# A two-layer vision transformer tower: another written-out job order for the first attention, and the value bias folded into the output bias once

## The edit

TensorE no longer adds the bias of the values in each image (two matmuls against a tile of ones). The setup multiplies the bias by the output weights in six matmuls and adds the product to `bo`, which the residual already adds. The tile of ones goes. For the first attention the lists of all engines but SP are written in another order; image offsets of many jobs change by one as the lists now begin at another place.

```diff
+    B = pb("B", [P, 512], F32)
+    bvh, bvl, W = out_bias
+    wh, wl, bo = W["wh"], W["wl"], W["bo"]
+    ocol = slice(2 * NG * P + E, 2 * NG * P + 2 * E)
...
             nc.vector.tensor_tensor(addend[:, :, :], pos[:, :, :], tokb[:, :, :], ALU.add)
+            dve.wait_ge(bias_done, 1)
+            nc.vector.tensor_tensor(bo[:, :], bo[:, :], B[:, 0:E], ALU.add)
+
+        @block.tensor
+        def _(pe):
+            pe.wait_ge(lo_done, len(loads))
+            for n, (b, tile, w) in enumerate([(bvh, 0, wh), (bvh, 1, wh), (bvl, 0, wh), (bvl, 1, wh), (bvh, 0, wl),
+                                              (bvh, 1, wl)]):
+                ins = nc.tensor.matmul(B[:, 0:E], b[:, tile, :], w[:, tile, ocol], start=n == 0, stop=n == 5)
+            ins.then_inc(bias_done, 1)
...
 ORDER = {
     0: {
-        "PE": ("pv2-1 max0+1 v+0 max2+1 div0-1 div1-1 sc0+0 max5+1 tok1+2 max1+1 sc1+0 tok0+2 oT-1 max3+1 pv0+0 "
-               "sc2+0 max4+1 oproj-1 xT+2 neg+1 pv1+0 kq4+2 kq5+2 kq0+2 kq2+2 kq3+2 kq1+2"),
-        "ACT": ("phigh+2 oc2-1 vc+0 ex0+0 ex1+0 os-1 oc0+0 ex2+0 xs+2 oc1+0 high4+2 high5+2 high0+2 high2+2 high3+2 "
-                "high1+2"),
-        "DVE": ("maxr1+1 tokr1+2 tokr0+2 maxr3+1 maxr4+1 rr-1 qm+1 st-1 spread-1 low4+2 low5+2 low0+2 low2+2 low3+2 "
-                "low1+2 maxr0+2 maxr2+2 dv0+0 dv1+0 maxr5+2"),
-        "POOL": ("plow+2 osplit-1 xsplit+2 xres+1 keys+1 norm-1"),
+        "PE": ("pv1-1 kq0+1 kq2+1 kq3+1 kq4+1 kq1+1 pv2-1 max0+1 kq5+1 sc0+0 max1+1 div1-1 div0-1 v+0 max5+1 sc1+0 "
+               "tok0+2 max3+1 tok1+2 oT-1 max2+1 sc2+0 pv0+0 max4+1 oproj-1 xT+2 neg+1"),
+        "ACT": ("xs+1 oc1-1 high0+1 high2+1 high3+1 high4+1 high1+1 phigh+2 high5+1 oc2-1 ex0+0 vc+0 ex1+0 os-1 oc0+0 "
+                "ex2+0"),
+        "DVE": ("low0+1 low2+1 low3+1 low4+1 low1+1 maxr0+1 low5+1 maxr1+1 dv1-1 dv0-1 maxr5+1 tokr0+2 maxr3+1 "
+                "tokr1+2 maxr2+1 maxr4+1 rr-1 qm+1 st-1 spread-1"),
+        "POOL": ("plow+2 osplit-1 keys+1 xsplit+2 xres+1 norm-1"),
         "SP": ("load+2 store-1"),
     },
...
-            def values(out, xv, tiles, bias):
+            def values(out, xv, tiles):
                 for tt, (t0, m) in enumerate(tiles):
-                    ins = tokens_by_weights(out[0:m, tt * E:tt * E + E], xv, slice(t0, t0 + m), vcol, tt == 0, not bias)
-                    if bias:
-                        ins = nc.tensor.matmul(out[0:m, tt * E:tt * E + E], ones2[:, 0:m], W["bv2"][:, 0, :],
-                                               start=False, stop=True, skip_group_check=True)
+                    ins = tokens_by_weights(out[0:m, tt * E:tt * E + E], xv, slice(t0, t0 + m), vcol, tt == 0, True)
                 return ins
```

More of the change, by code:

```diff
@@ L68, in run_steps, with setup @@
         body(t, t % 2, t + 1 < n, t < n, True)
-def setup(nc, loads_all, consts_d, masks, ident, ident16, sem, sb, sums, scratch, fill_d, tokens):
+def setup(nc, loads_all, consts_d, masks, ident, ident16, sem, sb, pb, sums, out_bias, scratch, fill_d, tokens):
     loads = [x for x in loads_all if x[1].dtype == F16]
@@ L77, in setup @@
     hi_done, lo_done, const_done = sem("hi_done"), sem("lo_done"), sem("const_done")
-    padded = sem("padded")
+    padded, bias_done = sem("padded"), sem("bias_done")
+    B = pb("B", [P, 512], F32)
+    bvh, bvl, W = out_bias
+    wh, wl, bo = W["wh"], W["wl"], W["bo"]
+    ocol = slice(2 * NG * P + E, 2 * NG * P + 2 * E)
     with nc.Block() as block:
@@ L172, in attention @@
     patches = [sb(n_(f"patch{i}"), [P, KD, NT], F32) for i in range(2)] if L0 else None
-    ones2 = sb(n_("ones2"), [P, P], F16) if L0 else None
     ph = sb(n_("ph"), [P, KD, NT], F16) if L0 else None
@@ L422, in _ @@
                     weights_by_tokens(F[:, 1 + g, 0:NSC], xs[1], kcol(g), NSC).then_inc(ctx_pe, 1)
-                values(F[:, 0, :], xs[1], token_tiles(NSC), False).then_inc(ctx_pe, 1)
+                values(F[:, 0, :], xs[1], token_tiles(NSC)).then_inc(ctx_pe, 1)
                 pe.wait_ge(ctx_act, 5)
@@ L514, in body @@
                     pe.wait_ge(done["xs"], nth("xs", 0, img))
-                    ins = values(out, xs[k], qtiles, L0)
+                    ins = values(out, xs[k], qtiles)
                 elif kind == "max":
@@ L726, in _ @@
                 pool.memset(x[:, :, :], 0.0)
-            if L0:
-                pool.tensor_scalar(ones2[:, :], ident[:, :], 0.0, masks[:, C_ROW01:C_ROW01 + 1], ALU.mult, ALU.add)
             pool.memset(rstd[:, :], 0.0).then_inc(const_ready, 1)
@@ L1748, in single @@
             return t
[L1750 to L1754, removed]
         wa = []
@@ L1761, in vit_tower @@
             w["bqk"] = single(f"bqk{n}", a[f"bqk{n}"], [P, 2 * NG])
-            if n == 0:
-                w["bv2"] = two_rows("bv0", a["bv0"], [P, 1, E])
             w["bo"] = single(f"bo{n}", a[f"bo{n}"], [P, E])
             wa.append(w)
+        bvh, bvl = halves("bv0", a["bv0"], [P, 2, P])
         wa[0]["wth"], wa[0]["wtl"] = halves("wtok", a["wtok"], [P, KD, E])
@@ L1795, in phase @@
                 f(sem, sb, pb, *args)
-        phase(lambda sem, sb, pb: setup(nc, loads, a["consts"], masks, ident, ident16, sem, sb,
-                                        (pos, tokb, wa[0]["addend"]), scratch, a["pos"], NB * NT))
+        phase(lambda sem, sb, pb: setup(nc, loads, a["consts"], masks, ident, ident16, sem, sb, pb,
+                                        (pos, tokb, wa[0]["addend"]), (bvh, bvl, wa[0]), scratch, a["pos"], NB * NT))
         phase(lambda sem, sb, pb: attention(nc, 0, NB, None, scratch[0], wa[0], masks, ident, ident16, None,
@@ L1853, in lay_out @@
     d["sc"] = sc
[L1855 to L1858, removed]
     w1 = f["L0_ffn_W1"].transpose(1, 0, 2).reshape(E, NEXP * KD * P)
@@ L1865, in lay_out @@
     d["b1_1"] = f["L1_ffn_b1"].reshape(KD, P).T
-    d["bv0"] = two_rows(bq[None, 2 * E:])
+    bv = np.zeros((P, 2, P), np.float32)
+    bv[:, 0], bv[:EB, 1] = bq[2 * E:2 * E + EA, None], bq[2 * E + EA:, None]
+    d["bv0"] = bv
     d["b2_0"] = np.broadcast_to(f["L0_ffn_b2"], (P, NEXP, E))
```

## What the kernel has to compute

```python
qkv = x @ W_qkv + b_qkv
q, k, v = jnp.split(qkv, 3, axis=-1)          # each to (B, 12, N, 16)
attn = jax.nn.softmax(jnp.einsum('bhnd,bhmd->bhnm', q, k) * SCALE, axis=-1)
out = jnp.einsum('bhnm,bhmd->bhnd', attn, v)
out = out.transpose(0, 2, 1, 3).reshape(B, N, C)
h = _layernorm(h + out @ W_out + b_out)
```

## Baseline

| What | us |
|---|---|
| median of three runs (lowest, highest) | 3470.93 (3469.05, 3471.44) |
| the profiled execution's own time, its span | 3467.32, 3465.5 |
| PE busy in the span (TensorE matmul) | 3027.3 (87%) |
| DVE busy (VectorE) | 2422.3 (70%) |
| ACT busy (ScalarE) | 2166.8 (63%) |
| POOL busy (GpSimd) | 1763.0 (51%) |
| first attention, 100 to 800 us: PE, DVE, ACT, POOL busy | 689.72, 549.75, 502.48, 472.79 |

### Its profile

The page is one execution under the profiler, slowest core; times in us unless marked ns, Lnnn a source line. Parts: engine busy times, 40 slices in busy tenths (PEclk is TensorE's granted clock), DMA queues, the critical chain, the costliest instruction groups (busy, mean ns, idle before and its releaser), DMA issues. The chain is left out here.

```text
span 3465.5 us, 117972 instructions
## 1 busy us (share of the span) xinstructions
PE 3027.3 (87%) x42770; PEld 2282.7 (66%) x42771; DVE 2422.3 (70%) x5813; ACT 2166.8 (63%) x3891; POOL 1763.0 (51%) x2405
## 2 busy tenths in 40 slices
PE   5999999999996869998688888888888888688887
PEld 4777777777766857776466666666666666466665
DVE  3777777777764546666577777777777777466666
ACT  3777777777762246665366666666666666566665
POOL 2666666666655712222355555555555555444454
PEclk9999999999995589999799999999999999899999
DMA  2111111111116632222000000000000000011111
GB/s 80 49 49 52 45 51 52 44 52 52 44 33 203 205 85 70 68 72 69 12 22 17 16 16 18 19 16 16 16 20 16 16 16 20 20 41 41 48 41 45
DMA packets 170906, 162.16 MB, mean 47 GB/s; under 512 B 57726, under 2 KB 153057, under 8 KB 170689
## 3 DMA queue, kind: packets, MB, share of 16 engines
q1 hardware_dynamic: 143198, 134.91, 13.3%
q0 software_dynamic: 14992, 25.98, 2.4%
q10 hardware_dynamic: 12627, 0.05, 0.2%
HBM read 101.78 MB, written 59.13 MB: 46 GB/s over the span
## 5 line engine op out<-in xcount | busy, mean ns | idle before, releaser
L675 DVE TENSOR_REDUCE a_nmax<-a_F 69x2 f16<-69x786 f32 (+3 forms) x1152 | 1104.6, 979 | 352.8 <-PE a_F L485 200.7
L583 ACT ACTIVATE a_p<-a_S 128x788 f32<-128x788 f32 (+2 forms) x1152 | 884.9, 821 | 243.9 <-PE a_S L441 236.2
L395 PE MATMUL a_F<-a_xs,sb_attn_hi 128*128 128x197 f16 x2313 | 419.7, 266 | 12.3 <-DVE a_nmax L675 5.4
L736 POOL TENSOR_TENSOR a_settle<-a_settle 1x1 f32<-1x1 f32 x577 | 106.5, 185 | 634.7 <-DVE a_otok L689 253.5
L456 PE MATMUL a_F<-a_p,a_v 128*32 128x197 f32 (+1 forms) x6144 | 361.1, 351 | 0.2 <-DVE a_xtok L642 0.2
L395 PE MATMUL a_F<-a_xs,sb_attn_lo 128*128 128x197 f16 x1542 | 354.1, 264 | 0.0
L485 PE MATMUL a_F<-a_kq 32*128 32x197 f16 (+1 forms) x1536 | 210.3, 269 | 92.9 <-DVE a_nmax L675 62.0
L395 PEld LDWEIGHTS a_F<-a_xs,sb_attn_hi 128*128 128x128 f16 x2313 | 234.0, 103 | 67.4 <-issue 30.3
L809 POOL TENSOR_SCALAR a_h<-a_r,a_mv,a_rstd 128x192 f32<-128x192 f32 (+1 forms) x256 | 256.4, 1002 | 0.1
L797 POOL TENSOR_TENSOR a_xres<-a_xtok,sb_bo 128x384 f32<-128x384 f32 x128 | 128.5, 1004 | 246.3 <-DVE a_r L696 246.3
L485 PEld LDWEIGHTS a_F<-a_kq 32*128 32x128 f16 (+1 forms) x1536 | 82.1, 99 | 254.2 <-DVE a_nmax L675 134.8
(11 more groups left out here) (245 smaller groups left out, 8735.3 us busy)
## 6 DMA issues: line engine op xcount, KB each, us to landing
a_patch<-xp SPq DMA_DIRECT2D x64, 591.0 KB, 3.8
x_xtok<-grouped SPq DMA_DIRECT2D x36, 384.0 KB
h<-a_h SPq DMA_DIRECT2D x128, 96.0 KB
grouped<-x_h SPq DMA_DIRECT2D x36, 288.0 KB, 2.3
rt_xtok<-h SPq DMA_DIRECT2D x33, 288.0 KB, 4.2
f_xtok<-h SPq DMA_DIRECT2D x33, 288.0 KB, 3.0
out<-f_h SPq DMA_DIRECT2D x33, 288.0 KB, 2.4
rt_raw<-w SPq DMA_DIRECT2D x18, 384.0 KB, 4.1
```

Source lines behind the costliest of these rows:

```text
L395: ins = nc.tensor.matmul(out, l, rr, start=n == 0, stop=n == len(pairs) - 1, skip_group_check=True)
L583: ins = nc.scalar.activation(probs[(k * U + idx) % SETS][kt][0:m, :, :], S[0:m, :, kt * NT:kt * NT + NT], ACT.Exp, scale=scale)
L675: ins = nc.vector.tensor_reduce(out=dst, in_=src, op=ALU.max, axis=AX.X, negate=True)
```

## Expected

TensorE, busy 394.07 of 400 us, was taken to set the first attention's pace. The terms -11 - 13 + 13 + 2 gave about -9, taken as -12 since waits partly hide each other: 3459 us, range 3438 to 3477.

## Measured

About level: a run takes 0.3% more time than it did.

The changed kernel took 3481.02 us (median of nine runs, 3476.45 to 3488.01), the kernel before 3469.53 us (nine runs, 3467.16 to 3476.62). The ratio is 1.003 with a 95% interval of 1.002 to 1.0039: slower by 0.3%, some 11 us, where 3459 us was forecast.

A forecast was written before the change was run, and what follows sets the result against it.

The forecast's parts named there:

- What leaves TensorE's stream is gained nearly whole: First attention, TensorE: removing two bias matmuls per image saves 0.17 us per image, 11 us for 64 images.
- max1 behind kq5 and sc0 keeps about the same distance, and the gap stays: First attention, TensorE: the shift matmul's existing wait for VectorE's 0.99 us reduction stays unchanged in the new order.
- The wait of the token matmuls for the split of the patches: First attention, TensorE: the new order removes their wait for the patches' low half, about 0.2 us per image, 13 us.
- The feared wait of div1 for ScalarE's copy: First attention: div1 waits for copy oc2, now behind phigh and high5, some 0.2 us per image, 13 us back.
- The way to the slower side that was named: First attention: phigh, high5, oc2, div1 cost 0.5 us per image and delay ex0; 32 us against 24 gained, about 3481 us.
- The setup, estimated at 2 us: Setup before the image loop: six matmuls, a larger load and an extra addition cost perhaps 2 us once.

## Afterwards

### Why the prediction was wrong

Times per image are mean distances between the starts of GpSimd's split job `plow`, which runs once per image. The jobs `max0` to `max5` each fill two PSUM banks that VectorE then reduces to a maximum, and a job that reuses a bank waits for that reduction.

**The main cause.** The forecast was 3459 us with 3438 to 3477 as the range, the result 3481.02 against 3469.53. The change slowed the first attention from 15.34 to 15.53 us per image, because the new order puts TensorE behind two of VectorE's reductions (0.98 us each) with too little other work between, and turns its loop at a place where TensorE stands still for 0.28 us in every second image, while the matmuls that it removes had cost nothing in the old order. The numbers that show it: with the old order put back and the folded bias kept, the kernel ran at 15.34 us per image (3466.88 us against 3468.28 for the kernel before); with the new order alone it ran at 15.69 (3485.74 us). With every reduction halved the new order fell by 0.73 us per image and the old one by 0.16; with the loop turned elsewhere the new order fell by 0.085.

Where an image's time went can be read from the starts of TensorE's jobs. The table gives means over the images between 110 and 950 us, from the start of a job to the start of the job behind it:

| TensorE's time per image, us | before | after |
|---|---|---|
| values job `v`, twelve matmuls before, ten after | 1.20 | 0.93 |
| `sc0` | 0.36 | 0.61 |
| both `div` jobs | 0.87 | 1.14 |
| the six `max` jobs, with `sc1` and `sc2` | 2.61 | 2.38 |
| the six `kq` jobs, of which `kq5` now stands apart | 2.71 | 2.81 |
| `neg` and `pv2`, where the loops turn | 1.27 | 1.32 |
| all others | 6.33 | 6.33 |
| sum | 15.34 | 15.53 |

**"What leaves TensorE's stream is gained nearly whole": a step that failed.** It booked 11 us for the two bias matmuls per image. Folding the bias in the old order gave 0.9994 of the time (0.9986 to 1.0003), and 15.339 against 15.343 us per image. The two matmuls stood in the values job, and the job behind it needs the banks that the reduction of `max0` frees. In one image the last bias matmul started at 615.60, the reduction ended at 615.77, the next job started at 615.83. TensorE counted as busy for 394 of 400 us, but a matmul is shown as busy for 0.25 us while the next starts after 0.08, so most of that wait lay under the tail of the last matmul. In the new order the same two matmuls do cost 0.16 us per image (15.69 against 15.53), as the values job stands behind its wait there and nothing holds up the job after it. So the 11 us are wrong for the old order and nearly right for the new one. With the order changed first and the bias folded second, the order lost 0.34 us per image and the fold gave 0.16 back.

**"max1 behind kq5 and sc0 keeps about the same distance, and the gap stays": wrong, and the larger miss.** The distance was counted in work and seemed equal, 0.44 + 0.36 us for kq5 and sc0 against 1.0 us for the values job. The wait between them was about 0.10 us per image before, mean of both images of a pair (0.15 in the one that the prediction read), and 0.25 after: `sc0` holds the engine for 0.61 us in place of 0.36. And a second wait for a reduction was overlooked: the bank of the values job follows from TensorE's list, and in the new list it is one that the reduction of `max1` frees. The job started at 611.04, just after that reduction ended at 610.99. From the first `div` job to the values job pass 1.14 us, and 0.68 where the reductions are short, so that wait takes some 0.46 us. With each reduction cut to 98 of the 197 keys (0.57 us) the new order ran at 14.80 us per image, 0.73 faster; the old order with the folded bias gained 0.16 by the same cut, to 15.17. So the new order is the better one if the reductions are short and the worse one as they are: its loss hangs on their length. Not all of the 0.73 us lies at these two waits: 0.13 is a shorter way from `xT` to `neg`, which the old order gains too, and 0.13 the gap at the turn of the loop, which also goes.

**The wait of the token matmuls for the split of the patches, forecast to go for 13 us: this step was right.** In the kernel before the `max` job ahead of the token matmuls held TensorE for 0.52 us, and one like it that nothing holds up (`max4`) for 0.27, so the wait was 0.25 us per image, 16 us; after the change it is gone, as are the 15.8 us of weight-load idle in 40 images. It is nearly the whole of the 0.24 us that the `max` jobs became shorter. The two new waits outweigh it.

**The feared wait of div1 for ScalarE's copy, 0.2 us per image: it did not come.** The copy ended at 609.75 and `div1` started at 609.89, behind `max1`. It was hidden behind the waits for the reductions, and showed only with the short ones (0.21 us ahead of `div1`). The way to the slower side that was named, this chain at 0.5 us per image and 3481 us, gave the right time by the wrong mechanism: that was luck.

**Not thought of: where the loop turns.** The new list of TensorE begins between `neg`, which follows the last reduction, and `pv1`. In every second image 0.28 us passed there. With the list begun six jobs later and all else equal the kernel took 3473.48 us in place of 3481 and 15.44 us per image in place of 15.53: 5.4 us of the pace's 11.8. The turn costs in the kernel before too, 0.19 us in every second image ahead of `max0`.

**The setup, estimated at 2 us, cost about 1 us.** The first split job started at 30.55 us in place of 29.55 with the fold alone. Over all profiled executions, one of each kernel, it started at 30.45 to 31.05 us in the five with the fold and at 29.39 to 30.28 in the three without.

What stays open: why the turn of the loop costs 0.28 us behind `neg` and less elsewhere wasn't tried further; that TensorE's sequencer is ahead of its work elsewhere, and not where it has just waited for a reduction, is argued only. The waits ahead of `max1` and of the values job are sized from the traces; no run removed one of them and left the other.

### What to carry to other kernels

Before booking work that leaves the pacing engine, look at the job behind it: if that one starts just after another engine's job ends (here 0.06 us after), the work may stand in a wait, and what it frees can go to that wait, whatever the busy share says. When a written-out order is changed, list for each job which release its buffer waits for and when that release comes, since a rule that hands out the banks can tie a job to another engine that it had nothing to do with. Try more than one place for the turn of a loop: the same sequence of jobs cost 0.085 us per image more with the turn behind a wait for another engine. That work in the queue is what hides it wasn't shown.

### What the runs showed that was not expected

- The same sequence of TensorE jobs ran 5.4 us faster in 64 images only for beginning its loop at another job; the mean per image went from 15.53 to 15.44 us. The Trainium skill, page "Advanced Engine Details and Errata", section "Control Flow Timing", gives about 51 ns for a branch and 108 ns for a compare with branch. The gap of 0.28 us seen here is more than these two together, so by that page the branch alone would not explain it; no run takes it apart.
- The two bias matmuls were free in the old order even with short reductions: 15.17 us per image with them (3460.04 us against 3474.62) and 15.17 without (3456.22 against 3474.62), as the token matmuls behind them waited for the split of the patches all the same, 0.46 us each time without them and 0.29 with them.
- A reduction over 788 elements per partition took 0.98 us and one over 392 took 0.57 us, so 0.41 us for 396 elements, about 1 ns each, and some 0.16 us besides. The Trainium skill, page "VectorE: DVE Perf Modes", section "Rules for kernel authors", says to expect the plain rate of `tensor_reduce` and to consider restructuring where it is on a hot path. On the second half of this the runs agree: halving the elements was worth 0.73 us per image in the new order, four times what the whole change cost per image (0.184 us). On the rate, no run here compares two.
